# A graph network: no count scatters among the gathers of the message statistics pass

### What is the reference?

```python
# layer 0
m = relu(bn(concat(h[src], edge_rep[dst]) @ W1))     # statistics over all 50000 edges
edge_new = segment_sum(m, dst)
aggregate = segment_sum(edge_new[dst], src)          # = C @ edge_new, C[src, dst] = number of edges
# then two dense layers with batch norm
# layer 1: norm = dinv[row] * edge_weight * dinv[col]; three times
agg = segment_sum(out[row] * norm, col)              # = a dense matrix of edge weights @ out
out = out + relu((0.1 * agg + 0.9 * x0) @ conv_w[li])
# layer 2: attention over the heads of single edges; layer 3
out = segment_sum(sigmoid(a1[row] + a2[col]) * x0_j[col], row)   # the counts again
```

### What does the change do?

One constant changes. In the loop over the gathers, `add_counts(C_PER)` after every fourth gather now issues nothing. The counts that it issued are issued by the loop behind it, which runs until no count is left and has 4, 3 or 7 weights after every 7 counts.

```diff
 C_FIRST = 98
-C_PER = 1
+C_PER = 0
 W_FROM, W_PER, W_MID = 42, 4, (4, 3, 7)
```

### Where does the old version spend its time?

The page is one execution under the profiler, slowest core; times in us unless marked ns, Lnnn a source line. Parts: engine busy times, 40 slices in busy tenths (PEclk is TensorE's granted clock), DMA queues, the critical chain, the costliest instruction groups (busy, mean ns, idle before and its releaser), DMA issues. The chain is left out here.

```text
span 3569.3 us, 38369 instructions
## 1 busy us (share of the span) xinstructions
PE 2435.0 (68%) x11894; PEld 1981.0 (55%) x11894; DVE 2247.0 (63%) x4208; ACT 1353.9 (38%) x2765; POOL 1751.3 (49%) x1293
## 2 busy tenths in 40 slices
PE   5787645555555367740079976049999999965998
PEld 4522245555555246530069834048988988853788
DVE  6899768988888788850044424025565555617787
ACT  4488645445444100000033333024434434333775
POOL 0157777777777788888867777730000000033000
PEclk8898855555555588875589987569999999966999
DMA  9992356666666867742267511146645545331355
GB/s 351 359 361 26 37 155 192 196 186 196 191 185 196 161 170 189 189 95 0 0 169 182 128 1 1 0 113 178 182 124 170 178 140 172 109 83 29 111 171 175
DMA packets 339433, 521.99 MB, mean 146 GB/s; under 512 B 144969, under 2 KB 226690, under 8 KB 332194
## 3 DMA queue, kind: packets, MB, share of 16 engines
q1 hardware_dynamic: 197144, 446.27, 39.2%
q0 software_dynamic: 135920, 61.61, 14.9%
q10 hardware_dynamic: 6170, 11.66, 1.1%
HBM read 370.82 MB, written 148.58 MB: 146 GB/s over the span
## 5 line engine op out<-in xcount | busy, mean ns | idle before, releaser
L1056 PE MATMUL banks<-rows_r,lhs_r 128*128 128x448 f32 x3500 | 900.4, 372 | 422.8 <-issue 241.5
L1056 PEld LDWEIGHTS banks<-rows_r,lhs_r 128*128 128x128 f32 x3500 | 667.8, 191 | 494.1 <-issue 413.2
L669 POOL DMA_INDIRECT counts<-wts x391 | 616.1, 1576 | 315.1 <-DVE wts L1448 153.2
L678 POOL DMA_INDIRECT weights<-wts x391 | 635.1, 1624 | 221.9 <-issue 218.0
L498 DVE SCALAR_TENSOR_TENSOR ring_r<-ring,dinv,rows_r 128x896 fp32r<-128x896 f32 (+1 forms) x300 | 303.4, 1033 | 467.6 <-ACT rows_r L486 467.6
L1056 PE MATMUL banks<-ring_r,lhs_r 128*128 128x448 f32 x1750 | 526.6, 371 | 0.0
L686 POOL DMA_INDIRECT reg<-tab_p,w x440 | 430.6, 979 | 134.1 <-issue 124.7
L486 ACT ACTIVATE rows_r<-ring,dinv 128x896 fp32r<-128x896 f32 (+1 forms) x300 | 284.8, 951 | 541.8 <-PE banks L1056 346.7
L734 POOL DMA_INDIRECT el<-tab_l,base_i x25 | 24.0, 961 | 812.0 <-DMA tab_l<-reg 804.7
L1140 PE MATMUL banks<-lhs_r,oT 128*128 x440 | 216.7, 493 | 273.1 <-issue 145.1
L496 DVE TENSOR_TENSOR ring_r<-ring,rows_r 128x896 fp32r<-128x896 f32 x200 | 191.7, 971 | 326.4 <-ACT rows_r L484 326.1
(11 more groups left out here) (250 smaller groups left out, 3607.1 us busy)
## 6 DMA issues: line engine op xcount, KB each, us to landing
ring<-weights SPq DMA_DIRECT2D x225, 448.0 KB, 3.3
ring<-counts SPq DMA_DIRECT2D x150, 448.0 KB, 3.4
zbuf<-reg SPq DMA_DIRECT2D x220, 256.0 KB, 3.3
reg<-zbuf SPq DMA_DIRECT2D x55, 1024.0 KB, 4.8
counts<-ring SPq DMA_DIRECT2D x25, 1568.0 KB, 15.7
weights<-ring SPq DMA_DIRECT2D x25, 1568.0 KB
ring<-cells SPq DMA_DIRECT2D x38, 448.0 KB, 4.3
ring<-weights SPq DMA_DIRECT2D x75, 224.0 KB, 3.2
```

The costliest lines, as they stand in the source:

```text
L669: pool.indirect_dma_start(counts, bass.IndirectOffsetOnAxis(ap=ix_c[:, k:k + 1], axis=0), vals_c[:, k:k + 1], None, compute_op=ALU.add).th ...
L678: pool.indirect_dma_start(weights, bass.IndirectOffsetOnAxis(ap=ix_w[:, k:k + 1], axis=0), vals_w[:, k:k + 1], None, compute_op=ALU.add).t ...
L1056: m = pe.matmul(bank[:, 0:BLK], lhs[part], rows[:, c:c + BLK], start=first, stop=last)
```

### How long did it take before?

| | before |
|---|---|
| median of three runs | 3566.7 us |
| profiled execution | 3571.05 us, span 3569.3 us |
| TensorE busy | 2435.0 us (68%) |
| VectorE busy | 2247.0 us (63%) |
| GpSimd busy | 1751.3 us (49%) |
| count scatters, L669 | 391, 616.1 us |
| weight scatters, L678 | 391, 635.1 us |
| gathers, L686 | 440, 430.6 us |
| granted TensorE clock, mean | 0.77 of full speed |

### What did the forecast say?

GpSimd was taken to set the time: pass ending at 1173, counts at 2083, plus TensorE's 416 us gives 2499 against 2370, 129 us later, taken as 123. Forecast 3690 us, 8 times in 10 between 3645 and 3725.

### Faster or slower?

Run time went up by 3.0%.

The changed kernel took 3676.17 us (median of 8 runs, 3672.16 to 3677.87) beside 3569.5 us of the kernel before on the same chips (8 runs, 3563.37 to 3578.93): a ratio of 1.0296, 95% interval 1.0285 to 1.0307. The profiled execution took 3670.16 us, its span is 3668.4 us against 3569.3.

The account below looks back on a forecast made before the run.

Parts of the forecast that it names:

- GpSimd sets the kernel before, both in the pass and behind it: Gathered pass and stretch behind: GpSimd issues almost back to back, 607 of 775 us busy, then 303 scatters in 569 us.
- The pass shrinks only to VectorE's pace, to about 720 us: Gathered pass: GpSimd could finish gathers in 555 us, VectorE has 659 us of work; pass ends at 1173 instead of 1228.
- 485 scatters follow before the last count, 910 us, and it lands 286 us later: Behind the pass: 293 counts and about 192 weights at 1.88 us each, so the counts end near 2083.
- From the counts TensorE needs the same 416 us: From the end of the counts until TensorE is ready for the next layer: 416 us as before, reaching 2499.
- The weights no longer decide: End of GpSimd's stream: 160 weights left at 2.4 us, about 380 us, end at 2465, before TensorE is ready at 2499.
- The way to the other side, a pass of 555 us, because VectorE's work shrinks when GpSimd writes less: Gathered pass: counts end at 1918, weights near 2355, time stays at 3562 us; chance of within 0.2% was 0.02.
- the terms of the sum: Up to layer 1: pass ending at 1173, 910 us of scatters to 2083, 416 us of TensorE to 2499.
- the last term: From the end of the counts to TensorE's readiness for the next layer: 416 us.
- I took 6 us off the sum: Whole kernel: 129 us later by the sum, taken as 123, as part of VectorE's unexplained idle time may go too.

### Why was the prediction right, and where its terms were off?

The main cause of the 3% is GpSimd's idle time in the gathered pass. GpSimd issues all gathers and scatters in one stream, and layer 1 needs the end of that stream. In the kernel before it never waited in the pass: 550 transfers with 0.3 us between them, 775 us. With the 110 counts taken out the gathers alone need 1.27 us each, 557 us, but VectorE has 653 us of its own work in the pass, and the pass took 697 us; GpSimd stood idle for 140 us beyond its fixed gaps. The stream behind the last gather grew by 109 scatters of 1.85 us (the 110th stood behind it already), 202 us, less 36 us. Most of the 36 us are waits: the first scatter of every seven waits until all the earlier ones into its matrix have landed, scatters into the other matrix in between hide that, and with fewer weights left alone at the end (167 for 240) the waits at group starts came to 59 us for 86. So the last weight started 86.5 us later: 79 us less up to the last gather, 166 us more behind it. The runs show it from three sides. With weights in the place of the counts, so that the pass was full again, the kernel took 3600.0 us, though its last count started 99 us later than before. With the pass unfilled and the counts as early as before, because only one weight stood behind every 7 counts, it took 3749.3 us; the lost time came back as late weights, together with 75 us more of waits at group starts. With 200 us of VectorE's work left out of the unfilled pass, the pass ended 48 us earlier and the kernel 47, while the same cut in the kernel before moved nothing (ratio 1.0009).

- *GpSimd sets the kernel before, both in the pass and behind it*: right. The cut on VectorE that changed nothing shows it for the pass; behind it 303 scatters up to the last count had only 7 us of waits beyond their fixed 0.3 us each.
- *The pass shrinks only to VectorE's pace, to about 720 us*: right in kind, 23 us too long (697). I had counted as removable only the 54 us of VectorE's idle time put down to gathers. The idle time ahead of the sum of gathered rows fell from 118.2 to 41.7 us, 76 us, so a part of the time that the profile put down to nothing was also time spent waiting for GpSimd.
- *485 scatters follow before the last count, 910 us, and it lands 286 us later*: the number was right and the price, 1.88 us each, was a little high: the stretch took 899 us, 1.85 each, and the last count came 251 us later. The old stretch, from which I had the price, held 7 us of waits beyond the fixed 0.3 us, the new one 1.3.
- *From the counts TensorE needs the same 416 us*: right, 415 us from the last count's start to TensorE's last product ahead of layer 1.
- *The weights no longer decide*: right by a hair, and partly by luck. I had the last weight at 2465, 34 us ahead of layer 1 at 2499. But of the 391 weights 32 stand ahead of the pass and 192 between it and the last count, so 167 were left after it and not 160, and 15 us pass between the last weight and layer 1's first product (2354.5 to 2369.8 in the kernel before). With both, my own figures give 2083 + 167 x 2.4 + 15 = 2499 for the weights as well: a tie, so this step did not follow from them. Measured, the weights alone would have let layer 1 start between 2456 and 2461 (an estimate: 15 to 20 us after the last weight, as in the runs that waited for it), and it started at 2467, 420.5 us after the last count. The share of 4, 3 and 7 weights balances both ends almost exactly, so of the 97 us only some 6 to 11 belong to the lateness of the counts. The rest would be there by the weights alone.
- *The way to the other side, a pass of 555 us, because VectorE's work shrinks when GpSimd writes less*: its work went from 659 to 653 us, no more. Even with 200 us of it left out, the pass took 647 us. The unchanged time that I gave for this case did not follow from my terms either: with the counts at 1918, the terms of the sum put layer 1 at 1918 + 416 = 2334, 36 us before its old start, which would be faster and not the same.
- What I had not seen is the wait at every seventh scatter. It did not hurt the forecast, since the changed kernel alternates more and not less, but it spoiled my expectations for the runs that changed the order: with no weights among the counts the kernel took 3845.4 us where I expected 3655 to 3680, and with one weight for the count after every fourth gather and almost none among the counts behind the pass it took 3655.8 where I expected 3560 to 3575.

The sum gave a start of layer 1 at 2499 and it came at 2467. Of these 32 us, 24 are the end of the pass and 11 the price of the scatters behind it; the last term was 3 us too short (419 us from 2048 to 2467 for 416). That the time was met within 14 us (3690 for 3676.2) is in part luck: I took 6 us off the sum, added it to a median of the kernel before that lies 4 us under its profiled execution, the part behind the start of layer 1 came out 2 us longer, and the median of the changed kernel lies 6 us above its profiled execution, 3670.2.

### What carries over to other kernels?

When one engine issues a stream whose end is waited for, fill the places where it would wait for others: work moved out of such a place is paid behind it, unless the place itself shrinks by as much. It cannot shrink below the next engine's busy time, which the profile shows, and it may stop well above it (here 697 us for 653 us of VectorE's work, and 647 for 453 when that was cut). Which work fills the place mattered little here: weights did nearly as well as counts. Before reordering such a stream, look at which waits the present order hides: a chain that waits for its own landings is cheap only while something else stands between its links.

### What did the runs show of the hardware?

- An indirect scatter that adds 128 values held GpSimd for 1.55 us and 0.3 us of gap. Where only scatters into one matrix stood in the stream, the first one behind a wait for all before it started 2.1 to 2.3 us after the end of the record ahead of it while TensorE stood idle for lack of weights, and up to 6.9 us after it beside the dense products of layer 0's aggregation. With at least three scatters into the other matrix between, the gap was 0.3 us in the changed kernel (0.5 us in excess over 42 groups of counts); with one between, the excess was 24 to 34 us over 42 groups. The Trainium skill, "DMA: Bandwidth & Descriptors", section "Anatomy of one DMA — SWDGE (gpsimd) path", gives about 2.0 us fixed for a transfer of this kind, most of it the receipt of the write in the target memory. The gaps of 2.1 to 2.3 us are of that size, but they begin only where the record ends; counted from the start of the record it was 3.6 to 3.9 us here, and the measured time decides.
- The scatters took 1.62 us in the mean where they stood among the gathers and 1.55 us in the stretch behind them.
- The granted clock of TensorE was 0.50, its lower level of 1.2 GHz, in the gathered pass whatever stood in it, at 411 to 416 us of TensorE's busy time in 647 to 779 us, and 0.91 on average from the first products of layer 0's aggregation until TensorE was ready for layer 1 (366 of 413 us busy).
